# Layer 2 of a four-layer graph network: how the maxima stage builds its masked logits, and which engines build them

**Profiler page.** How to read it: one execution, slowest core, us unless ns; L and a number is a source line. 1 busy time by engine, 2 the same in 40 slices (tenths; PEclk the granted TensorE clock), 3 DMA queues, 4 the chain that set the end, 5 groups by cost and what they waited for, 6 DMA issues and landing times. The chain is left out here.

```text
span 2078.1 us, 20029 instructions
## 1 busy us (share of the span) xinstructions
PE 1571.7 (76%) x6956; PEld 647.9 (31%) x6956; DVE 1582.0 (76%) x1548; ACT 1169.9 (56%) x1164; POOL 200.9 (10%) x108
## 2 busy tenths in 40 slices
PE   4995757776457877587788878763955869999985
PEld 2662423332222323322222222222432333333332
DVE  5334338889769999799999999965088976888873
ACT  2660156764339999298888988850013953444432
POOL 0000057767200000000000000000000000000000
PEclk9998879999879999699999999985976988999998
DMA  7100022122110101144444545430002434555531
GB/s 292 56 1 22 0 46 67 62 66 71 58 42 31 41 31 41 61 142 152 152 132 152 163 152 163 130 88 23 0 1 102 162 112 149 165 171 166 171 122 41
DMA packets 65113, 197.28 MB, mean 95 GB/s; under 512 B 8995, under 2 KB 13230, under 8 KB 61166
## 3 DMA queue, kind: packets, MB, share of 16 engines
q1 hardware_dynamic: 65014, 196.01, 29.3%
HBM read 167.48 MB, written 28.51 MB: 94 GB/s over the span
## 5 line engine op out<-in xcount | busy, mean ns | idle before, releaser
L1293 ACT ACTIVATE l_E<-l_ps 128x1024 f32<-128x1024 f32 x256 | 252.7, 1013 | 30.9 <-PE l_ps L1242 30.7
L1287 ACT ACTIVATE l_ps<-l_X,l_ad 128x1024 f32<-128x1024 f32 x171 | 191.3, 1118 | 38.8 <-DVE l_X L1312 28.4
L838 DVE TENSOR_TENSOR_SCAN l_hs<-l_dA,l_state,l_dBu 128x512 f32<-128x512 f32 x128 | 156.8, 1266 | 54.3 <-POOL l_dBu L582 39.0
L1842 PE MATMUL l_acc<-l_W,l_hW 128*128 128x512 f32 x384 | 187.7, 612 | 12.5 <-DVE l_W L1982 6.0
L1092 ACT ACTIVATE l_t<-l_masked,l_ad 128x2048 bf16<-128x2048 f32 x96 | 183.8, 1962 | 21.7 <-PE l_masked L1077 14.0
L1239 PE MATMUL l_ps<-l_rows,ident_b 128*128 128x512 bf16 x512 | 159.3, 393 | 44.5 <-DMA l_BT<-l_masks 33.4
L1253 PE MATMUL l_acc<-l_E,l_V 128*32 128x512 f32 x1024 | 141.7, 626 | 57.9 <-ACT l_E L1293 36.7
L1931 ACT ACTIVATE l_U<-l_ps,l_e 128x1024 f32<-128x1024 f32 x96 | 106.8, 1113 | 138.5 <-PE l_ps L1831 138.5
L1982 DVE TENSOR_TENSOR l_W<-l_U,adjT 128x1024 f32<-128x1024 f32 x96 | 117.4, 1223 | 63.5 <-ACT l_U L1931 63.1
L1312 DVE SCALAR_TENSOR_TENSOR l_X<-adjT,w_L_eW,l_AS 128x1024 f32<-128x1024 f32 x128 | 157.1, 1278 | 5.2 <-DMA l_AS<-l_as_rows 5.2
L1312 DVE SCALAR_TENSOR_TENSOR l_X<-adjT,w_L_eW,x_nat 128x1024 f32<-128x1024 f32 x128 | 157.3, 1278 | 0.2 <-ACT l_ps L1287 0.2
(11 more groups left out here) (336 smaller groups left out, 2639.8 us busy)
## 6 DMA issues: line engine op xcount, KB each, us to landing
l_BT<-l_masks SPq DMA_DIRECT2D x128, 512.0 KB, 3.5
l_mk<-l_masks SPq DMA_DIRECT2D x96, 512.0 KB, 3.5
adjT<-in_adjT SPq DMA_DIRECT2D x16, 1024.0 KB, 5.7
l_bc<-l_b_rows SPq DMA_DIRECT2D x64, 256.0 KB, 3.1
l_masks<-l_neg SPq DMA_DIRECT2D x16, 512.0 KB, 2.9
l_masks<-l_BT SPq DMA_DIRECT2D x16, 512.0 KB, 3.7
l_masks<-l_rows SPq DMA_DIRECT2D x8, 512.0 KB, 2.6
l_masks<-x_nat SPq DMA_DIRECT2D x8, 512.0 KB, 2.6
```

The costliest lines, as they stand in the source:

```text
L838: v.tensor_tensor_scan(hs[:, g % HR, cb, :], dA[:, (CB * g + cb) % AR, :], dBu[:, g % 2, cb, :], state[:, g % DS, cb:cb + 1], ALU.mult, AL ...
L1287: act.activation(ps[:, g % PR, :, :].rearrange("p q c -> p (q c)"), X[:, g % XR, :], ACT.Prelu, bias=ad[:, jb, h:h + 1], alpha=0.2).then_i ...
L1293: act.activation(E[:, g % ER, :], ps[:, g % PR, :, :].rearrange("p q c -> p (q c)"), ACT.Exp).then_inc(s_e, 1)
L1842: mm = pe.matmul(acc[:, q, :], hW[:, jb, :], W[:, g % 2, ds(q * CH, CH)], start=jb == 0, stop=jb == NB - 1, skip_group_check=True)
```

**Timings so far.**

- median of 3 runs: 2080.11 us
- the profiled execution's own time: 2079.89 us
- its span in the profile: 2078.1 us
- PE (TensorE) busy: 1571.7 us, 76%
- DVE (VectorE) busy: 1582.0 us, 76%
- ACT (ScalarE) busy: 1169.9 us, 56%
- POOL (GpSimd) busy: 200.9 us, 10%
- mean granted TensorE clock: 0.912

**Task.**

```python
def _L2_gnn_ref(x, adj_matrix, W, attn_src, attn_dst, edge_W, edge_b, ...):
    h = (x @ W.T).reshape(n, H, D)                    # n = 2048, H = 8, D = 16
    a_src = jnp.einsum('nhd,hd->nh', h, attn_src)
    a_dst = jnp.einsum('nhd,hd->nh', h, attn_dst)
    attn = a_src[:, None, :] + a_dst[None, :, :]
    attn = attn + adj_matrix[:, :, None] * edge_W[:, 0] + edge_b
    attn = jnp.where((adj_matrix > 0)[:, :, None], attn, -jnp.inf)
    attn = jnp.where(attn >= 0, attn, ALPHA * attn)
    attn = jax.nn.softmax(attn, axis=1)
    h_out = jnp.einsum('ijh,jhd->ihd', attn, h).reshape(n, H * D)
    ...
```

**Modification.** The masked logits of all 8 heads are now made in PSUM. PSUM holds four groups of 128x1024 f32: two parities of the head, two halves of the row. A group is begun with the mask and head 0 (or 1), and for the heads 2, 4, 6 (3, 5, 7) one more matmul adds the difference of the weights, `dI[h] = ident * (eW[h] - eW[h-2])` with rounded steps, on top of what it holds, after it was read. ScalarE reads six heads (0, 1, 3, 4, 6, 7) in halves, with the bias; VectorE reads heads 2 and 5 from PSUM itself, with bias and maximum in one instruction. In block 0 the results go into R and there is no memset. GpSimd makes BT and ab; it may start on block jb when TensorE is through with block jb-2.

```diff
@@ layer2_maxima @@
-        eI = k.sb(ctx, "l2_eI", [P, H2 - 2, P], BF16)
+        TR = 4
+        TO_VECTOR, TO_SCALAR = (2, 5), (0, 1, 3, 4, 6, 7)
+        NV, NA = len(TO_VECTOR), len(TO_SCALAR)
+        dI = k.sb(ctx, "l2_dI", [P, H2, P], BF16)
...
+        def taken(jb, h, half):
+            if h in TO_VECTOR:
+                return s_d, 2 * (jb * NV + TO_VECTOR.index(h)) + half + 1
+            return s_t, 2 * (jb * NA + TO_SCALAR.index(h)) + half + 1
         with k.block() as block, ExitStack() as pctx:
-            masked = k.ps(pctx, "l2_masked", [P, 2, 4, CH])
+            masked = k.ps(pctx, "l2_masked", [P, 2, 2, 2, CH])
             @block.sync
             def _(sp):
                 for jb in range(NB):
-                    sp.wait_ge(s_bt, 2 * jb + 1)
-                    if jb:
-                        sp.wait_ge(s_ms, 16 * jb)
-                    sp.dma_start(masks[jb], BT[jb % 2]).then_inc(s_ms, 16)
-                sp.wait_ge(s_ms, 16 * NB)
+                    sp.wait_ge(s_bt, jb + 1)
+                    sp.dma_start(masks[jb], BT[jb % 2]).then_inc(s_ms[jb % 2], 16)
+                for n in range(2):
+                    sp.wait_ge(s_ms[n], 8 * NB)
+            @block.gpsimd
+            def _(pool):
+                for jb in range(NB):
+                    u = jb % 2
+                    if jb >= 2:
+                        pool.wait_ge(s_sum, 2 * H2 * (jb - 1))
+                        pool.wait_ge(s_ms[u], 16 * (jb // 2))
+                    if jb == NB - 2:
+                        pool.wait_ge(k.s_again, 16)
+                    pool.tensor_scalar(BT[u], k.adj_rows(jb), 0.0, -BIG, ALU.is_le, ALU.mult).then_inc(s_bt, 1)
+                    pool.tensor_copy(ab[u], k.adj_rows(jb)).then_inc(s_ab, 1)
             @block.tensor
             def _(pe):
-                for tt in range(0, NB // 2):
-                    for u, h in ((u, h) for u in range(2) for h in range(PE0, H2)):
-                        jb = tt * 2 + u
-                        pe.wait_ge(s_bt, jb * 2 + 2)
-                        pe.wait_ge(s_t, jb * ACTH + (h + 4 if h < PE0 + 2 else h + 5))
-                        for c in range(NC):
-                            pe.matmul(masked[:, h % 2, c, :], eI[:, h - PE0, :], ab[u][:, ds(c * CH, CH)], start=True, stop=False)
-                            mm = pe.matmul(masked[:, h % 2, c, :], k.ident_b[:, :], BT[u][:, ds(c * CH, CH)], start=False, stop=True)
-                        mm.then_inc(s_sp, 1)
+                pe.wait_ge(s_dw, 3 * H2)
+                for jb in range(NB):
+                    u = jb % 2
+                    for h in range(H2):
+                        for half in range(2):
+                            if h >= 2:
+                                pe.wait_ge(*taken(jb, h - 2, half))
+                            elif jb:
+                                pe.wait_ge(*taken(jb - 1, h + H2 - 2, half))
+                            if h == 0 and half == 0:
+                                pe.wait_ge(s_bt, jb + 1)
+                                pe.wait_ge(s_ab, jb + 1)
+                            for q in range(2):
+                                i = ds(half * HALF + q * CH, CH)
+                                if h < 2:
+                                    pe.matmul(masked[:, h % 2, half, q, :], k.ident_b[:, :], BT[u][:, i], start=True, stop=False, skip_group_check=True)
+                                mm = pe.matmul(masked[:, h % 2, half, q, :], dI[:, h, :], ab[u][:, i], start=False, stop=h >= H2 - 2, skip_group_check=True)
+                            mm.then_inc(s_sum, 1)
             @block.scalar
             def _(act):
-                act.sem_inc(s_t, ACTH)
-                for jb in range(0, NB):
-                    for h in range(1, H2):
-                        act.wait_ge(s_r, jb * H2 + h + 1)
-                        bias = ad[:, :, :].rearrange("p b h -> p (b h)")[:, ds(jb * H2 + h, 1)]
-                        if h < PE0:
-                            act.activation(t[:, h % 4, :], k.adj_rows(jb), ACT.Identity, scale=w["L2_eW"][:, h:h + 1], bias=bias).then_inc(s_t, 1)
-                        else:
-                            act.wait_ge(s_sp, jb * (H2 - PE0) + h - PE0 + 1)
-                            k.carry(act, k.act_waits)
-                            act.activation(t[:, h % 4, :], masked[:, h % 2, :, :].rearrange("p c i -> p (c i)"), ACT.Identity, bias=bias).then_inc(s_t, 1)
+                for jb in range(NB):
+                    for a, h in enumerate(TO_SCALAR):
+                        n = (jb - 1) * NA + a
+                        if n >= TR:
+                            act.wait_ge(s_m, n - TR + 1)
+                        for half in range(2):
+                            act.wait_ge(s_sum, 2 * (jb * H2 + h) + half + 1)
+                            out = (R[:, h, :] if jb == 0 else t[:, n % TR, :])[:, ds(half * HALF, HALF)]
+                            act.activation(out, masked[:, h % 2, half, :, :].rearrange("p q c -> p (q c)"), ACT.Identity, bias=ad[:, jb, h:h + 1]).then_inc(s_t, 1)
             @block.vector
             def _(v):
-                step = k.steps.on(v)
-                step(v.memset(R[:, :, :], -BIG))
-                for h in range(PE0, H2):
-                    step(v.tensor_scalar(eI[:, h - PE0, :], k.ident[:, :], w["L2_eW"][:, h:h + 1], None, ALU.mult))
-                v.sem_inc(s_r, 4)
-                def tiles(jb, u):
-                    if jb >= NB - 2:
-                        v.wait_ge(k.s_again, 16)
-                    if jb >= 2:
-                        v.wait_ge(s_ms, 16 * (jb - 1))
-                    v.tensor_scalar(BT[u], k.adj_rows(jb), 0.0, -BIG, ALU.is_le, ALU.mult).then_inc(s_bt, 1)
-                    v.tensor_copy(ab[u], k.adj_rows(jb)).then_inc(s_bt, 1)
-                def compare(jb, u, more):
-                    v.wait_ge(s_bt, jb * 2 + 2)
-                    v.tensor_scalar(t[:, 0, :], ab[u], w["L2_eW"][:, 0:1], ad[:, :, :].rearrange("p b h -> p (b h)")[:, ds(jb * H2, 1)], ALU.mult, ALU.add).then_inc(s_m, 1)
-                    v.wait_ge(s_m, jb * 3 + 1)
-                    v.tensor_tensor(t[:, 0, :], t[:, 0, :], BT[u], ALU.add).then_inc(s_m, 1)
-                    v.wait_ge(s_t, jb * ACTH + 1 + ACTH)
-                    v.tensor_tensor(t[:, 1, :], t[:, 1, :], BT[u], ALU.add).then_inc(s_m, 1)
-                    for h in range(2):
-                        v.wait_ge(s_m, jb * 3 + h + 2)
-                        v.tensor_tensor(R[:, h, :], R[:, h, :], t[:, h, :], ALU.max).then_inc(s_r, 1)
-                    for h in range(PE0, H2):
-                        if h == 4 and more:
-                            tiles(jb + 1, 1 - u)
-                        v.wait_ge(s_t, jb * ACTH + h + ACTH)
-                        v.tensor_tensor(R[:, h, :], R[:, h, :], t[:, h % 4, :], ALU.max).then_inc(s_r, 1)
-                    v.wait_ge(s_r, jb * H2 + H2 + 4)
-                tiles(0, 0)
-                for tt in range(0, NB // 2 - 1):
-                    compare(tt * 2, 0, True)
-                    compare(tt * 2 + 1, 1, True)
-                compare(NB - 2, 0, True)
-                compare(NB - 1, 1, False)
+                for h in range(H2):
+                    if h < 2:
+                        v.tensor_copy(dwb[:, h:h + 1], w["L2_eW"][:, h:h + 1]).then_inc(s_dw, 1)
+                        v.wait_ge(s_dw, 3 * h + 1)
+                        v.tensor_copy(dw[:, h:h + 1], dwb[:, h:h + 1]).then_inc(s_dw, 1)
+                        v.wait_ge(s_dw, 3 * h + 2)
+                    else:
+                        v.tensor_tensor(dwb[:, h:h + 1], w["L2_eW"][:, h:h + 1], dw[:, h - 2:h - 1], ALU.subtract).then_inc(s_dw, 1)
+                        v.wait_ge(s_dw, 3 * h + 1)
+                        v.tensor_tensor(dw[:, h:h + 1], dw[:, h - 2:h - 1], dwb[:, h:h + 1], ALU.add).then_inc(s_dw, 1)
+                        v.wait_ge(s_dw, 3 * h + 2)
+                    v.tensor_tensor(dI[:, h, :], k.ident_b[:, :], dwb[:, h:h + 1].broadcast_to([P, P]), ALU.mult).then_inc(s_dw, 1)
+                def compare(jb, h):
+                    if jb == 0:
+                        return
+                    a = TO_SCALAR.index(h)
+                    n = (jb - 1) * NA + a
+                    v.wait_ge(s_t, 2 * (jb * NA + a) + 2)
+                    if n >= NA:
+                        v.wait_ge(s_m, n - NA + 1)
+                    v.tensor_tensor(R[:, h, :], R[:, h, :], t[:, n % TR, :], ALU.max).then_inc(s_m, 1)
+                def direct(jb, h):
+                    d = jb * NV + TO_VECTOR.index(h)
+                    for half in range(2):
+                        v.wait_ge(s_sum, 2 * (jb * H2 + h) + half + 1)
+                        src = masked[:, h % 2, half, :, :].rearrange("p q c -> p (q c)")
+                        r, bias = R[:, h, ds(half * HALF, HALF)], ad[:, jb, h:h + 1]
+                        if jb == 0:
```

(33 more changed lines are left out.)

**Outcome.** The kernel now needs 1.5% more time.

| | before | after |
|---|---|---|
| median | 2079.19 us | 2111.53 us |
| runs | 2077.7 to 2082.83 (4) | 2109.05 to 2114.66 (4) |
| span of the profile | 2078.1 us | 2107.3 us |
| ratio after to before | | 1.0146, 95% interval 1.0133 to 1.016 |
| first matmul of the stage at | 609.0 us | 600.1 us |

The change makes the kernel slower by 32 us. The stage starts its matmuls 9 us earlier and then takes 273.8 us for 16 blocks, where 234.7 us were taken: 39 us more. Behind the stage nothing of that size moves.

A forecast was written before the change was run, and what follows sets the result against it. VectorE and ScalarE, level at 11.9 us a block, were to bound the stage at 12.2 us a block, 40 us less over 16 blocks; with 10 us back at the start, 2080 - 40 - 10 = 2030 us. Predicted 2031, between 2017 and 2052.

The forecast's parts named there:

- VectorE sets the pace before, 14.7 us a block: In the 16 blocks before the change, VectorE was said to set the pace, busy for 230.6 of 235 us.
- Per block afterwards VectorE keeps six maxima at about 1.17 us in a stream: VectorE's remaining maxima in each block of the changed stage were priced at 7.0 us, part of its 11.9 us.
- Four direct reads at 1.28 us: VectorE's four new 128x1024 reads per block, priced like the fused instruction less a little overlap, were to take 4.9 us.
- ScalarE at 0.99 us a read, a block at 12.2 us: ScalarE's twelve reads cost 11.9 us a block, level with VectorE; 0.3 us for handing work over makes 12.2.
- TensorE at 9.7 us a block: TensorE falls from 48 to 40 matmuls a block, at 0.24 us each.
- GpSimd's conversions at 3.1 to 4.7 us each: GpSimd's two 128x2048 conversions a block were to fit under 12 us with one block of lead.
- About 10 us back at the start: At the stage's start the 13.7 us memset goes, replaced by some 7 us of small steps and GpSimd's first conversions.
- The chain of small steps: At the stage's start, 24 small steps overlapping GpSimd's first mask and copy were to take some 7 us together.
- Nothing behind the stage moves: After the stage, the rest of the kernel was expected to keep its time.
- its strongest way to the other side: In the blocks, GpSimd's work and VectorE's two-input maxima exclude each other at SBUF, group ring stalls: over 15.3 us, about 2092.

**Why the prediction was wrong.**

The main cause of the measured outcome is that GpSimd's two conversions of each block (the mask, and the bf16 copy) hold up VectorE's maxima, which have two inputs in SBUF. Of 90 maxima of 128x2048, 23 had to wait for a conversion: in the mean the 90 took 1.997 us each, where the same instruction had taken 1.217 us, and that is 70 us that the forecast did not have. The conversions cost this much by being run, and not by being late: of two kernels that differ only by conversions whose results nobody used and nobody waited for, the one with them took 2113.11 us and the one without 2030.99 us, 82.1 us less.

The prediction's sum was 2080 - 40 - 10 = 2030 us; the kernel took 2111.53 us. Step by step:

- VectorE sets the pace before, 14.7 us a block: held. It was busy for 230.6 of 235 us.
- "Per block afterwards VectorE keeps six maxima at about 1.17 us in a stream": this is the step that failed. It took the price of an instruction from a stage in which GpSimd stood still and used it in one in which GpSimd runs its conversions. The price there is 1.997 us in the mean, about 4.7 us more a block, and with the waits that follow a block took 17.1 us (273.8 over 16) in place of 12.2. Its sum has no term for it.
- Four direct reads at 1.28 us: held, 1.275 us. They read one tile in SBUF and one in PSUM, and 12 of them ran over a conversion without being stretched (all 60 took 1.27 to 1.29 us).
- ScalarE at 0.99 us a read, a block at 12.2 us: held where it could show. With the conversions left out ScalarE never paused, 180.9 us over 180 reads, and a block took 12.05 us, or 12.3 with the first and the last (197.3 over 16).
- TensorE at 9.7 us a block: 9.9 us with the conversions left out (157.8 over 16, granted clock 0.99), but 11.8 us in the changed kernel (189.1 over 16, clock 0.81). That is 69% of the stretch, against VectorE's 91%.
- GpSimd's conversions at 3.1 to 4.7 us each: the copy took 1.9 to 2.4 us, the mask 7.1 to 8.1 us, outside the range; the pair, 9.0 to 10.6 us, still fits in a block. That it fits was the wrong question. With GpSimd's tiles read by nobody the kernel took 2113 us, as the changed kernel's 2112, so that the tiles came late was not the cost.
- About 10 us back at the start: the first matmul came 9 us earlier, which is near by luck. Two of these 9 us lie ahead of the stage; from VectorE's last copy before it to the first matmul it is 15.1 us in place of 22.0. The chain of small steps took 14.6 us and not 7, since three of them were caught by a conversion (4.34, 1.88 and 4.34 us for 0.16 to 0.29). With both conversions given to VectorE, where none was caught, copy to matmul took 7.6 us, a gain of 14 us: 10 was too low for a chain of 7, and the caught steps made up for it.
- Nothing behind the stage moves: held, 1234.4 us from the last maximum to the end before and 1233.3 us after.

The prediction named this very mechanism as its strongest way to the other side, at 2092 us, and gave slower 0.06. Its figures for it were not right either. By the 15.3 us a block that it gave as the least, the kernel would stand at 2080 us (16 x 15.3 less 235, less 10), and 2092 needs 16.1 us a block. It let the two engines exclude each other for all of GpSimd's 8 us, where GpSimd took 9.8 us in the mean and held VectorE up for 4.7. The trace of before seems to invite that low chance: in layer 1, 95 of VectorE's 128 scans overlap a GpSimd product of two SBUF tiles, and all take 1.25 to 1.28 us (duration in ns: least, median, most):

```profile
L838 DVE TENSOR_TENSOR_SCAN l_hs<-l_dA,l_state,l_dBu x128: 1253/1259/1284, 288.7 to 543.5; 128x512 f32<-128x512 f32 x128
```

But this says nothing of the maxima. The kernel declares the scan's first input, dA, in PSUM (`k.ps(pctx, "l1_dA", ...)`), so a scan reads only one tile of SBUF, as the direct reads do. In the whole trace of before every VectorE instruction that overlaps one of GpSimd has one of its two tiles in PSUM (dA, C, yp or pre): that trace had no price for the changed kernel's pair, two tiles in SBUF beside GpSimd. The Trainium skill, "SBUF — State Buffer", section "Who interferes with whom", states a rule that this stage follows: a VectorE instruction with two SBUF inputs contends with a GpSimd instruction that reads SBUF, and not with one that only writes it. By that rule the maxima were at risk; the trace of the changed kernel agrees (5.51 us for a maximum begun in the first 1.2 us of a mask, 1.21 us with GpSimd idle), and so does the kernel in which GpSimd only wrote zeros (1219 ns). The layer 1 scans, with one tile in SBUF, agree too.

The in-place groups and the direct reads, for their part, were worth having. With both conversions given back to VectorE the kernel took 2058.46 us, 0.9896 of before (0.9879 to 0.9913): 9 us less in the 16 blocks (VectorE busy for 213.9 us of them in place of 230.6), and a first matmul 15 us earlier, with the memset of 13.7 us gone.

**What to carry to other kernels.**

Before work goes to an idle GpSimd, list what VectorE runs at that moment and how many of its inputs lie in SBUF: here the two conversions of a block, which VectorE does in 2.4 us, took 9.8 us on GpSimd and held VectorE up for 4.7 us meanwhile. Look up in the code where each input lies: the names in a trace do not tell a tile in PSUM from one in SBUF, and an overlap that cost nothing may have had one of its tiles in PSUM. A duration is only as good as its neighbours: take it from a stretch in which the other engines do what they will do after the change, and when a mean has moved, look at least, median and most, since the median of the maxima never moved. To tell "too late" from "in the way", let the work run on tiles that nobody reads.

**What the runs showed of the hardware.**

- The maxima are held up for a part of GpSimd's instruction only. The 13 maxima that began in the first 1.2 us of a mask took 5.51 us each, 4.3 us over their own 1.21, while the mask took 7.1 to 8.1 us. One that began 4.2 us into a mask took 1.36 us, and those that began 5.5 us or more into it 1.21 us. For the copy it was 1.7 us over, of 2.44.
- It goes both ways. A mask that began together with a maximum took 8.15 us, those that began while one was running 7.3 us or more, and 7.1 us where almost nothing was left of one, or none ran. The copy took 2.44 us behind a maximum with 0.7 us still to run, and 1.89 us alone.
- The size of VectorE's tile made no difference: an instruction on 128x1 and one on 128x128, which take 0.16 and 0.29 us elsewhere, took 4.34 us each beside a mask.
- Left alone, GpSimd's mask (compare and multiply, 128x2048 f32 to bf16) takes almost four times its cast of the same tile, 7.09 against 1.89 us; its memset of 128x2048 f32 takes 1.80 us.
- With one of its two tiles in PSUM VectorE was not held up by a GpSimd that reads SBUF: 95 scans of 128x512 f32 beside GpSimd's products (2.35 us each) took 1.25 to 1.28 us, and 12 direct reads beside conversions 1.27 to 1.29 us. No run tried other instructions of GpSimd beside VectorE instructions with two tiles in SBUF than the two conversions and the memset.
